# The first chunk of the last stage computed inside the last unit of the attention

**Profile.** How to read it: one execution, slowest core, us unless ns; L and a number is a source line. 1 busy time by engine, 2 the same in 40 slices (tenths; PEclk the granted TensorE clock), 3 DMA queues, 4 the chain that set the end, 5 groups by cost and what they waited for, 6 DMA issues and landing times. The chain is left out here.

```text
span 864.4 us, 17595 instructions
## 1 busy us (share of the span) xinstructions
PE 790.0 (91%) x5356; PEld 497.2 (58%) x5356; DVE 584.0 (68%) x810; ACT 419.3 (49%) x846; POOL 234.5 (27%) x436
## 2 busy tenths in 40 slices
PE   4889999999947999999999999999999998699997
PEld 2677888888835454444444454444444442488886
DVE  4558647476248578888888887898888830556764
ACT  2333132141101477777777767777777765221221
POOL 3244224343000122212211222212211220456341
PEclk9999999999965599999999999999999975699999
DMA  9735254360893615774467644775557017167621
GB/s 303 215 108 196 74 163 158 108 211 26 200 206 40 95 39 65 101 99 63 68 73 100 80 71 60 89 100 65 71 66 100 17 69 152 60 130 170 158 85 49
DMA packets 80338, 92.97 MB, mean 108 GB/s; under 512 B 42812, under 2 KB 44348, under 8 KB 79980
## 3 DMA queue, kind: packets, MB, share of 16 engines
q1 hardware_dynamic: 80300, 92.48, 53.1%
HBM read 56.96 MB, written 34.87 MB: 106 GB/s over the span
## 5 line engine op out<-in xcount | busy, mean ns | idle before, releaser
L1060 ACT ACTIVATE b_probs<-ps 128x512 f32<-128x512 f32 (+2 forms) x640 | 312.6, 558 | 169.4 <-PE ps L1190 164.3
L1112 DVE TENSOR_REDUCE b_top<-ps 128x2 f32<-128x1024 f32 (+2 forms) x256 | 232.4, 955 | 31.0 <-PE ps L1161 30.4
L1045 POOL TENSOR_SCALAR_AFFINE_SELECT b_probs<-b_probs 128x256 f32<-128x256 f32 x256 | 101.7, 409 | 384.0 <-ACT b_probs L1060 381.2
L1190 PE MATMUL ps<-b_q_pack,b_k_pack 50*128 50x512 f32 (+1 forms) x480 | 137.3, 401 | 0.2
L1161 PE MATMUL ps<-b_k_pack,b_q_pack 48*128 48x512 f32 (+3 forms) x400 | 102.8, 377 | 9.5 <-DVE b_top L1112 9.5
L1100 DVE TENSOR_REDUCE b_top<-ps 128x8 f32<-128x1024 f32 x64 | 77.2, 1223 | 41.0 <-PE ps L1176 41.0
L1206 PE MATMUL ps<-b_probs,b_v_pack 128*17 128x512 f32 (+1 forms) x960 | 101.4, 494 | 0.2
L1161 PEld LDWEIGHTS ps<-b_k_pack,b_q_pack 48*128 48x128 f32 x400 | 62.3, 195 | 66.5 <-DVE b_top L1112 46.7
L1190 PE MATMUL ps<-early_q_pack,early_k_pack 50*128 50x512 f32 (+3 forms) x288 | 91.9, 455 | 2.9 <-ACT b_probs L1060 2.9
L1190 PEld LDWEIGHTS ps<-b_q_pack,b_k_pack 50*128 50x128 f32 x480 | 66.1, 185 | 39.3 <-ACT b_probs L1060 37.7
L1161 PE MATMUL ps<-early_k_pack,early_q_pack 48*128 48x512 f32 (+3 forms) x240 | 64.8, 399 | 17.6 <-PEq L271 9.1
(11 more groups left out here) (131 smaller groups left out, 1205.6 us busy)
## 6 DMA issues: line engine op xcount, KB each, us to landing
q_scr<-a_parts SPq DMA_DIRECT2D x16, 512.0 KB, 3.9
k_scr<-a_parts SPq DMA_DIRECT2D x16, 512.0 KB, 2.8
b_q_pack<-q_scr SPq DMA_DIRECT2D x60, 128.0 KB, 5.5
b_k_pack<-k_scr SPq DMA_DIRECT2D x60, 128.0 KB, 5.9
early_q_pack<-q_scr SPq DMA_DIRECT2D x36, 128.0 KB, 5.9
early_k_pack<-k_scr SPq DMA_DIRECT2D x36, 128.0 KB, 6.2
v_scr<-a_v_tile SPq DMA_DIRECT2D x16, 272.0 KB, 4.5
a_x_in<-x SPq DMA_DIRECT2D x16, 256.0 KB, 2.6
```

Source lines behind the costliest of these rows:

```text
L1045: pool.affine_select(out=diagonal, in_=diagonal, compare_op=ALU.is_ge, fill=0.0, base=0, pattern=[[0, PAIRS], [1, P]], channel_multiplier= ...
L1060: act.activation(probs[:, s % PBUF, e, pairs[0]:pairs[-1] + 1, 0:w], ps[:, exp_bank(r, j), 0:len(pairs) * w].rearrange("p (r n) -> p r n", ...
L1112: last = dve.tensor_reduce(kinds(kind, 1, 1)[:, e, :, 0, q], banks[:, :, at:at + w], AX.X, ALU.max)
L1190: mm = pe.matmul(ps[:, exp_bank(r, j), n * w:(n + 1) * w], k_pack[r][rows_of(e, SROWS), pairs[n], kt * P:(kt + 1) * P], q_pack[r][rows_of( ...
```

**Timings so far.**

| what | us |
|---|---|
| median of the timed runs | 862.0 |
| the profiled execution, its time and its span | 866.11 and 864.4 |
| TensorE, VectorE, ScalarE, GpSimd busy | 790.0, 584.0, 419.3, 234.5 |
| last unit of the attention | 699.4 to 737.9 |
| granted clock at 695 to 700, as a share of full speed | 1.00 |
| issue of chunk 0's loads; DMA engines quiet again | 712.5 to 717.2; about 730 |
| one of the four scalings of chunk 0 on GpSimd (L196) | 1.29 |
| ScalarE copy of 128x512 to a hi part (L1388) | 0.62 |
| VectorE reciprocal of the sums (L176) | 1.75 |

**Reference program.**

```python
x = x + 0.5 * ffn(layernorm(x))
q, k, v = heads(layernorm(x) @ Wq.T + bq), ...          # 32 heads of 16
att = softmax(where(causal, q @ k.T / sqrt(16), -inf))
x = x + (merge(att @ v) @ Wo.T + bo)
x = x + 0.5 * ffn(layernorm(x))
# ffn(z) = z @ W + b + (z @ A_g.T) @ B_g.T + (z @ A_shared.T) @ B_shared.T, A_g and B_g by group of 256 tokens
```

**Modification.** Chunk 0 of stage C moves into the last unit of stage B: six-matmul pieces of its projections and base products, its transposes and its low-rank products stand between the rounds of that unit's scores and values. They use the PSUM banks of the maxima and the packs of q and k that are free there. The load and splitting of the output weights and the reciprocals of sequence 0 move two units ahead of the last (`left == 2`); the loads, scaling and hi parts of chunk 0 move one unit ahead (`left == 1`). Chunk 1's loads are issued inside the last unit. Stage C has three chunks. The lo part of the weights is now made by GpSimd in four pieces, in place of one operation of VectorE after the last unit.

```diff
+HALF_TERMS = len(TERMS) * NI // 2
+def project_half(pe, psum, left, right, half, done=None):
+    terms = [(0, 1), (1, 0), (0, 0)]
+    for m in range(half * HALF_TERMS, (half + 1) * HALF_TERMS):
+        (a, b), ic = terms[m // NI], m % NI
+        last = pe.matmul(psum, left(a, ic), right(b, ic), start=m == 0, stop=done is not None and m == len(terms) * NI - 1)
...
+CHUNK0 = {0: [("proj", 0, 0)], 1: [("proj", 0, 1)], 2: [("proj", 1, 0)], 3: [("proj", 1, 1)],
+          4: [("turn", 0), ("proj", 2, 0)], 5: [("proj", 2, 1)], 6: [("turn", 1), ("proj", 3, 0)], 7: [("proj", 3, 1)],
+          8: [("turn", 2), ("base", 0, 0)], 9: [("base", 0, 1)], 10: [("turn", 3), ("base", 1, 0)],
+          11: [("base", 1, 1), ("down", 0)], 12: [("down", 1)], 13: [("up", 0), ("up", 1)], 14: [("base", 2, 0)],
+          15: [("base", 2, 1)], 16: [("up", 2), ("base", 3, 0)], 17: [("base", 3, 1), ("up", 3)]}
+CHUNK0_TURNS = {9: 0, 13: 1, 17: 2, 21: 3}
+CHUNK0_DOWNS = {23: 0, 25: 1}
+CHUNK0_RSTD = {5: 0, 9: 1, 13: 2, 17: 3}
+W_OUT_AT = {20: 0, 22: 1, 24: 2, 26: 3}
+RESULT_AT = {24: 0, 27: 1, 30: 2, 33: 3}
+SUMS_AT = 14
+BELOW_DIAGONAL = [j for j, (s, e, pairs) in enumerate(EXPS) if s not in DIAG]
...
 # SyncE, stage B
+                if left == 2:
                     for c in range(2):
                         sp.wait_ge(*o_out[c][UNITS // BATCH - 1])
                     load_sums(sp, 0, sums, s_scr, s_loaded)
+                    sp.dma_start(w_out_raw[:, :, :], woT.rearrange("(c p) d -> p c d", p=P)).then_inc(w_loaded.sem, 16)
+                if left == 1:
                     sp.wait_ge(*r_out[0])
                     load_chunk(sp, 0, 0, 0, x1_scr, o_scr, r_scr, o_in, r_in, x1_in, o_loaded, x1_loaded)
-                else:
+                if left != 0:
                     neg_rows((r + 1) % NPACK, 0, place_taken[ring_at(u, RING.index(("turn", 0)))])
                 store(u, 0)
+                if left == 2:
+                    store_reciprocals(sp, 0, sums, r_scr, s_turned, r_out)
+                if left == 0:
+                    sp.wait_ge(*c_turned[CT - 1])
+                    load_chunk(sp, 1, 0, 1, x1_scr, o_scr, r_scr, o_in, r_in, x1_in, o_loaded, x1_loaded, c_sums_made[CT - 1])
...
 # GpSimd, stage B
                 for j, (s, e, pairs) in enumerate(EXPS):
+                    if left == 2 and j in W_OUT_AT:
+                        w_out_lo(W_OUT_AT[j])
+                    if left == 1 and j == BELOW_DIAGONAL[0]:
+                        scale_chunk(pool, 0, o_in, r_in, o_loaded, o_scaled)
+                    if left == 0 and j in CHUNK0_RSTD:
+                        rstd_of(CHUNK0_RSTD[j])
...
-            scale_chunk(pool, 0, o_in, r_in, o_loaded, o_scaled)
+            scale_chunk(pool, 1, o_in, r_in, o_loaded, o_scaled)
...
 # ScalarE, stage B, after the exponential j
+                    if left == 2 and j in W_OUT_AT:
+                        w_out_hi(W_OUT_AT[j])
+                    if left == 1 and j in RESULT_AT:
+                        result_hi(RESULT_AT[j])
+                    if left == 0:
+                        if j < GC:
+                            group_a_hi(act, a_fac, a_all, j, j, c_a_hi.sem)
+                        if j in CHUNK0_TURNS:
+                            turn_hi(CHUNK0_TURNS[j])
+                        if j in CHUNK0_DOWNS:
+                            h_hi_of(CHUNK0_DOWNS[j])
-            act.wait_ge(*w_loaded[0])
-            act.activation(w_out[0][:, :, :], w_out_raw[:, :, :], ACT.Copy).then_inc(w_hi.sem, 1)
...
 # VectorE, stage B
+                    if left == 2 and n == SUMS_AT:
+                        turn_sums(dve, 0, sums, s_loaded, s_turned)
+                if left == 0:
+                    chunk0()          # the lo parts, sums, norms and results of chunk 0, in one row
-            turn_sums(dve, 0, sums, s_loaded, s_turned)
-            dve.wait_ge(*w_hi[0])
-            dve.tensor_tensor(w_out[1][:, :, :], w_out_raw[:, :, :], w_out[0][:, :, :].bitcast(F32),
-                              ALU.subtract).then_inc(w_cut.sem, 1)
...
 # TensorE, stage B, at the end of round k
+                    if last and k in CHUNK0:
+                        for piece in CHUNK0[k]:
+                            chunk0(piece)
...
 # TensorE, stage C
-            pe.wait_ge(*w_cut[0])
-            with pe.Fori(0, NCH) as i:
+            with pe.Fori(0, NC) as i:      # NC = NCH - 1
                 chunk(i)
```

More of the change, by code:

```diff
@@ L93, in project @@
                              stop=(done is not None and n == len(terms) - 1 and ic == NI - 1))
+    if done is not None:
+        last.then_inc(done, 1)
+def project_half(pe, psum, left, right, half, done=None):
[3 more added lines that the diff above has]
+        last = pe.matmul(psum, left(a, ic), right(b, ic), start=m == 0, stop=done is not None and m == len(terms) * NI - 1)
     if done is not None:
@@ L260, in build @@
         scale = (r_in, sums, s_scr, r_scr, s_loaded, s_turned, r_out, o_scaled)
[L262 removed]
+        stage_b(nc, shared, q_scr, k_scr, v_scr, o_scr, pack0, loaded0, woT, x1_scr, out, start_c, scale)
         stage_c(nc, shared, x1_scr, o_scr, out, start_c, scale)
@@ L922, in stage_b @@
         PLACES, EXP_BANK, O_BANK = 2, 4, 7
+        with ExitStack() as below:
+            below.enter_context(nc.sbuf_tensor("b_q_place1", [P, 2, PAIRS, CH], F32))
+            sums_0 = below.enter_context(nc.sbuf_tensor("b_sums_0", [P, CT, D], F32))
         packs = [pack0] + [unit_pack(nc, ctx, "b", n) for n in range(1, NPACK)]
@@ L934, in stage_b @@
         ones = sb("ones", [2, CH], F32R)
+        q_1, k_1 = packs[1][0][:, :, :, :].rearrange("p c r n -> p (c r) n"), packs[1][1][:, :, :].rearrange("p r (c n) -> p (r c) n", n=CH)
+        q_2, k_2 = packs[2][0][:, :, :, :].rearrange("p c r n -> p (c r) n"), packs[2][1][:, :, :].rearrange("p r (c n) -> p (r c) n", n=CH)
+        o_t0, x_t0 = [q_1, k_1], [q_2, k_2]
+        h_t0 = packs[1][0][:, 0, :, :].rearrange("p g (n t) -> p g n t", n=2)
+        x_2, x_n0 = x1_in, o_in
+        stats, moments = sb("stats", [P, CT, 6]), sb("moments", [P, CT, 2])
+        var_eps, rstd = sb("var_eps", [P, CT]), sb("rstd", [P, CT])
         loaded = [loaded0] + [events(f"loaded{n}", 16 * LOADS) for n in range(1, NPACK)]
@@ L946, in stage_b @@
         o_out = [events(f"o_out{c}", 16 * (HG + 1), 1) for c in range(2)]
+        c_a_hi, c_a_cut, c_o_hi, c_o_cut = [events(f"c_{n}") for n in ("a_hi", "a_cut", "o_hi", "o_cut")]
+        c_proj_made, c_proj_taken, c_sums_made = [events(f"c_{n}") for n in ("proj_made", "proj_taken", "sums_made")]
+        c_st_ok, c_mom_ok, c_var_ok, c_rstd_ok, c_norm_ok = [events(f"c_{n}") for n in ("st_ok", "mom_ok", "var_ok", "rstd_ok", "norm_ok")]
+        c_turned, c_t_hi, c_t_cut = [events(f"c_{n}") for n in ("turned", "t_hi", "t_cut")]
+        c_h_made, c_h_hi, c_h_cut = [events(f"c_{n}") for n in ("h_made", "h_hi", "h_cut")]
+        c_ffn_made, c_ffn_taken, c_y_out = events("c_ffn_made"), events("c_ffn_taken"), events("c_y_out", 16 * CT)
         waited = events("waited")
@@ L955, in over_units, with acc_bank @@
         def over_units(eng, unit):
-            unit(0, 0, 0, True, False)
+            unit(0, 0, 0, True, None)
             with eng.Fori(0, TRIPLES) as i:
                 for n in range(1, NPACK + 1):
-                    unit(i * NPACK + n, n % NPACK, i + n // NPACK, False, False)
+                    unit(i * NPACK + n, n % NPACK, i + n // NPACK, False, None)
             for u in range(TRIPLES * NPACK + 1, UNITS):
-                unit(u, u % NPACK, u // NPACK, False, u == UNITS - 1)
+                unit(u, u % NPACK, u // NPACK, False, UNITS - 1 - u)
+        def acc_bank(t):
+            return (t + 1) % 2
         def ring_at(u, n):
@@ L977, in _ @@
         def _(sp):
+            out_view = out.rearrange("(t p) d -> p t d", p=P)
             def load(u, r):
@@ L997, in store, with unit @@
                 sp.dma_start(s_scr[bass.ds(u * HG, HG), half], o_t[HD:P:32, c, :]).then_inc(o_out[c].sem, 16)
-            def unit(u, r, i, first, last):
+            def unit(u, r, i, first, left):
                 neg_rows(r, 1, place_taken[ring_at(u, 0)])
-                if last:
-                    sp.dma_start(w_out_raw[:, :, :], woT.rearrange("(c p) d -> p c d", p=P)).then_inc(w_loaded.sem, 16)
+                if not first:
+                    sp.wait_ge(*pv_made[u * NS - 1])
+                if left is None or left >= 2:
+                    load(u + 2, (r + 2) % NPACK)
+                if not first:
+                    store(u - 1, 1)
+                if left == 2:
                     for c in range(2):
@@ L1005, in unit @@
                     load_sums(sp, 0, sums, s_scr, s_loaded)
[L1006 to L1013, removed]
+                    sp.dma_start(w_out_raw[:, :, :], woT.rearrange("(c p) d -> p c d", p=P)).then_inc(w_loaded.sem, 16)
+                if left == 1:
                     sp.wait_ge(*r_out[0])
```

(188 more changed lines are left out.)

5 lines of the change are left out of this document (3 added, 2 removed).

**After the run.** Run time went up by 1.3%.

The changed kernel takes 870.5 us, the median of four runs (867.7 to 876.2), beside 863.1 us for the kernel before in four runs (853.9 to 867.6). The ratio is 1.013, with a 95% interval of 1.008 to 1.019: slower by 1 to 2%, where -17 us had been forecast. A second set of runs gave 871.9 us (six runs) beside 864.5 us (seventeen), 1.016 (1.010 to 1.022).

The account below looks back on a forecast made before the run. The prediction took TensorE to bound both places the change touches. It summed -29 (stage C), -1 (pause), +10 (last unit) and +3 (two units ahead) to -17 us, forecasting 845 us, range 837 to 857.

Parts of the forecast that it names:

- The sum: Whole kernel: stage C, the pause, the last unit and the two units ahead together give -17 us, so 845 us.
- -29 for stage C: Stage C: one chunk fewer takes away 30.8 us if the clock stays up over the pause, 27.7 if it falls.
- -1 for the pause: Pause between the attention and stage C: about 1 us of it goes.
- +10 for the last unit: Last attention unit: at full clock, own matmuls some 20 us plus chunk 0's 27.7; grows from 38.5 to 48 to 49.
- +3 for the two units ahead: Two units before the last: GpSimd's scaling and ScalarE's copies wait for loads; with reciprocal and weights, 3 us.
- I expect the denser full-height matmuls to hold the clock up: Last attention unit: chunk 0's matmuls keep TensorE at full clock, so the unit grows by only 10 us.
- the strongest way to the other side: Last unit: clock falls anyway, 94 us at half speed, kernel about 889 us; slower by over 2% was given 0.05.

**Why the prediction was wrong.**

The main cause of the measured loss: what chunk 0 needs is prepared inside two units that have no room, with its transfers issued just before their use. ScalarE stood 9.0 us for the output weights (transfer issued 0.4 us ahead of the wait) and, one unit later, 5.7 us for GpSimd, which waited for chunk 0's reciprocals. TensorE idled with them, its granted clock fell to 0.50, and the two units grew from 27.8 us each to 40.6 and 38.1 us, 23 us together (18 us in a second trace, where they took 39.8 and 34.2 us). Issuing three transfers earlier (the output weights, chunk 0's loads and the sums that the reciprocals are made from), with all the work left in place, took the kernel from 871.9 to 861.7 us on one chip (1.016 to 0.998 of the time before). The weights' preparation alone, put into the kernel before, made that slower by 1.5% (interval 0.7 to 2.4%; medians 876.7 and 860.0 us).

The sum had been -29 for stage C, -1 for the pause, +10 for the last unit and +3 for the two units ahead. The first traces of the two kernels give -28.6, -1.1, +18.1 and +23.1, and -1.6 ahead of it all. So 20 of the 27 us between -17 and +10 lie in the term for the two units, and 8 in that for the last one.

- **"The two units ahead pay ... I put this at 3 us": the step that failed.** It measured 23 us, and 18 in the second trace. It did name the wait for chunk 0's loads. It did not look at when the weights' transfer would be issued, and it gave no reason why waits of engines that TensorE depends on should cost only 3 us, nor did it count the clock behind them. The two idle times of TensorE were 8.2 and 5.0 us; the rest of the 23 us is work at half clock behind them and the added work. That work alone is what 3 us would have paid for: where no such wait stood in them the units took 29.0 us (the first, with three transfers early) and 29.4 us (the second, with two), 1.2 and 1.6 us over before.
- **"At full clock the unit's own matmuls would need some 20 us, and chunk 0's another 27.7 us ... the last unit grows by 10 us": mis-sized.** With the clock at 1.00 throughout the unit took 54.3 us, not 48 to 49; in the first trace of the changed kernel 56.6 us, the first 5 us of it at half clock, left over from the wait before. A piece of six projection matmuls between the rounds takes 1.59 us (749.23 to 750.82), and others of that trace 1.49 to 1.60; half of a projection in stage C takes 1.40 us. Over 16 pieces that makes about 25 us in place of 22.3; with some 6 us of transposes and low-rank products, chunk 0 needs about 31 us there by this estimate, and the unit's own work has the other 23. Why a piece costs more there was not tested.
- **"I expect the denser full-height matmuls to hold the clock up": right.** The granted clock was 1.00 over the whole last unit in the three traces with chunk 0's loads issued early, and also in the second trace of the changed kernel. So the strongest way to the other side, 889 us with chunk 0 at half clock, did not come; the loss came from units that the sum had priced at 3 us.
- **"Taken away are 30.8 us ... or 27.7, about 1 us of the pause": right.** From ScalarE's first copy in stage C to the end the time fell by 28.6 us, and the pause from the last unit's end to that copy went from 5.9 to 4.8 us.
- **The sum even without the waits.** The forecast of 845 us would not have come then either: with the transfers early the kernel is level with before (ratios 1.001 with two of them, 0.998 with three, intervals between 0.995 and 1.005). One part of this is the last unit: at 54.3 us it costs 15.8 us more than the 38.5 of before, and not 10. Another is that one transfer's wait was traded for a small one elsewhere: the rows of maxima (small rows that the scores of a unit's second half need) stood behind chunk 0's loads in the queue, and in two of the three traces with those loads early the second of the three last units still took 34.4 and 34.0 us.
- **What stays open.** From the third unit from the end on, the trace with two transfers early (the output weights and chunk 0's loads) takes 213.3 us and the one with three 213.8, against 220.6 us in both traces of before, which would be a gain of 7 us. The timed runs don't show it (860.2 beside 860.0 us, and 861.7 beside 864.5). One reason that the records support: both traced executions of before were long ones. Their mean granted clock was 0.932 and 0.929; the median run beside the early transfers (860.0 us) had 0.945. As the clock has only two levels, that is 118 us at half clock in the first (2 x 0.068 x 864.4) and 94 us in the median one. Where those 24 us lie is not known, but the nine traces show one place that the change does not touch: at the start of the attention, between 240 and 320 us, the clock was at half for 48 us in five of them and for 58 to 61 us in four, and both traces of before are among the four. If the median execution is of the shorter kind, about 10 us of the 24 lie there. The last unit is the other candidate: it took 34.4 us, with the clock falling later, in the kernel with the weights' preparation alone. If the usual last unit of before is like that, chunk 0 saves 29 us in stage C, costs some 20 there, and the preparation takes most of the rest. This is argued, not shown.

**What to carry to other kernels.**

Work that is moved ahead into a full stage must bring its transfers further ahead still: in an engine that works in order, a copy that waits for its data holds all that stands behind it, and on TensorE the wait can cost more than its length, since the clock comes back only later (here 13.2 us of idle time went with 23 us). Before a stage at half clock is filled, ask for how many executions its trace speaks: here the mean granted clock of the kernel before ranged from 0.929 to 0.953 over its runs, and its time from 854 to 873 us. And when a wait is taken away, look for the one hidden behind it: here VectorE's wait for the sums showed once that for the weights was gone, and TensorE's wait for the rows of maxima once chunk 0's loads stood ahead of them in the queue.

**What the runs showed of the hardware that was not expected.**

The granted clock can fall although TensorE is busy almost all the time: in the last unit of before it went to 0.50 about 4 us into the unit, after the scores for the next unit had ended, with TensorE busy in 4.81 of the 5 us around the fall:

```profile
700.00:705.00 5.00, 4.81 (x32) 1.47 (x30) 0.28 (x1) 4.22 (x9) 1.60 (x4) 0.82 0.09 28
```

A second trace of the same kernel shows the fall at the same place, and the kernel with the weights' preparation alone some 11 us into the unit. With full-height matmuls between the same ones the clock stayed at 1.00 for 54.3 us. A short wait was enough too: with the transfers of the output weights and of chunk 0 both early, TensorE's idle time of 3.4 us behind VectorE's reciprocal went with a fall from 1.00 to 0.50, for some 3 us.

The score matmuls of a unit cost more when nothing of the other half of the rows runs beside them. In the last unit at full clock, two of them of 512 columns take 0.65 us until the next matmul starts (747.59 to 748.24). The Trainium skill, "TensorE: Matmul & The Clock Gate", Part 3, says that matmuls on different parts of the array's rows run concurrently; the trace of before agrees, where four of 512 columns, two of the running unit and two for the next one in the other half of the rows, start in pairs at 680.00 and 680.34 us, and the next matmul starts at 680.66. Chunk 0's matmuls use all 128 rows and cannot be such partners.
